# Twelve constant matmuls in TensorE's queue between the product of pair 1 and the second scores of pair 2

### Which function is being tuned?

```python
# attention, per head (causal):
log_D = where(ltr, log_f_cum[:, :, :, None] - log_f_cum[:, :, None, :] + ig[:, :, None, :], -inf)
D = exp(log_D - max_log_D)
C = (qh @ kh.T / sqrt(dh)) * D
h = (C / (max(abs(sum(C)), exp(-max_log_D)) + 1e-6)) @ vh      # then a norm per head
x = x + tanh(g_xattn[0]) * h_norm
# experts:
logits = relu(layernorm(x) @ rw1 + rb1) @ rw2 + rb2            # router, top 2 of 8, softmax
y = relu(disp @ ew1[e] + eb1[e]) @ ew2[e] + eb2[e]             # 1024 hidden units
x = x + tanh(g_ffn[0]) * sum_of_two(probs * y)
```

### Which lines change?

In body 2, TensorE gets twelve bf16 matmuls of the constant `tri` with itself, 512 columns each, into PSUM bank 5, whose contents nobody reads. They stand behind the second product of pair 1 and ahead of the second scores of pair 2. They wait once for `fm_ready`, which is raised when the transposed maxima that lay in bank 5 have been read, in body 0.

```diff
@@ -686,6 +686,14 @@
                 ins.then_inc(pfx_done, 1)
 
+            def busy_array(n):
+
+                pe.wait_ge(fm_ready, 1)
+                for q in range(n):
+                    pe.matmul(ps[:, 5, :].rearrange("p (a n) -> p a n", a=2), tri[:, 1, :],
+                              tri[:].rearrange("p a n -> p (a n)").unsqueeze(1).broadcast_to([P, 2, 2 * P]),
+                              start=True, stop=True)
+
             def body(j):
@@ -701,6 +709,8 @@
                 if has(j - 1):
                     pv(j - 1, 1)
                 hidden(j - 3, 6, 7)
+                if j == 2:
+                    busy_array(12)
                 if has(j):
                     scores(j, 1)
                 if has(j - 3):
```

### Where does the old version spend its time?

How to read it: one execution, slowest core, us unless ns; L and a number is a source line. 1 busy time by engine, 2 the same in 40 slices (tenths; PEclk the granted TensorE clock), 3 DMA queues, 4 the chain that set the end, 5 groups by cost and what they waited for, 6 DMA issues and landing times.

```text
span 482.4 us, 12349 instructions
## 1 busy us (share of the span) xinstructions
PE 429.6 (89%) x3206; PEld 379.1 (79%) x3207; DVE 292.1 (61%) x672; ACT 251.3 (52%) x501; POOL 221.9 (46%) x257
## 2 busy tenths in 40 slices
PE   3988799979998758599998999999899999999970
PEld 2767698869887634389987999999799999999970
DVE  2934757875888657286497545857855445555430
ACT  2557757755774560174584346648454444544430
POOL 1302553666676545404743754257744444443131
PEclk9999959996999979599999999999999999999986
DMA  8802333772316640654348332353322222212220
GB/s 243 268 0 94 113 107 131 283 86 72 132 47 192 158 89 3 228 175 120 52 122 276 58 62 43 98 124 51 44 42 34 44 44 42 35 33 33 25 24 11
DMA packets 44370, 46.33 MB, mean 96 GB/s; under 512 B 16704, under 2 KB 38848, under 8 KB 44208
## 3 DMA queue, kind: packets, MB, share of 16 engines
q1 hardware_dynamic: 35824, 35.66, 25.4%
q0 software_dynamic: 8512, 10.26, 13.0%
HBM read 36.24 MB, written 9.73 MB: 95 GB/s over the span
## 4 chain that ended last, share of the span: by engine, by line
PE 78%; DVE 5%; DMA 5%; issue 3%; ACT 3%; POOL 1%; another core or an unknown queue 1%; SPq 1%; DVEq 0%; POOLq 0%; ACTq 0%
PE ps L827 22%; PE ps L807 21%; PE ps L660 11%; PE ps L816 7%; PE ps L636 6%; PE ps L796 2%; PE ps L621 2%; PE ps L671 2%; PE ps L586 1%; DMA meta_s<-meta_tab 1%; DMA pairs<-in_x_dram 1%; DMA pairs<-xf_tab,meta_g 1%; PE ps L611 1%; PE ps L594 1%
## 5 line engine op out<-in xcount | busy, mean ns | idle before, releaser
L438 POOL TENSOR_TENSOR spare<-half 128x1 f32<-128x1 f32 x100 | 36.6, 366 | 148.6 <-ACT pairs L1369 57.8
L827 PE MATMUL ps<-w2h,hTh 128*128 x312 | 90.9, 292 | 3.3 <-DVE hTl L1168 3.2
L827 PE MATMUL ps<-w2h,hTl 128*128 x312 | 87.6, 281 | 0.0
L827 PE MATMUL ps<-w2l,hTh 128*128 x312 | 87.5, 281 | 0.0
L1465 POOL DMA_INDIRECT out_dram<-pairs,meta_s x39 | 66.3, 1700 | 23.4 <-POOL spare L438 17.9
L1369 ACT ACTIVATE pairs<-pairs,meta_s 128x256 f32<-128x256 f32 x39 | 19.9, 509 | 89.0 <-DVE pairs L1174 81.7
L827 PEld LDWEIGHTS ps<-w2h,hTh 128*128 128x128 f32 x312 | 59.3, 190 | 4.2 <-issue 4.2
L1159 DVE TENSOR_TENSOR pairs<-ps,b 128x512 f32<-128x512 f32 x78 | 50.2, 685 | 17.3 <-PE ps L816 17.3
L827 PEld LDWEIGHTS ps<-w2l,hTh 128*128 128x128 f32 x312 | 59.5, 191 | 0.0
L827 PEld LDWEIGHTS ps<-w2h,hTl 128*128 128x128 f32 x312 | 59.1, 190 | 0.0
L1364 ACT ACTIVATE hTh<-pairs 128x512 fp32r<-128x512 f32 x78 | 47.9, 632 | 19.7 <-DVE pairs L1159 19.6
(11 more groups left out here) (172 smaller groups left out, 851.8 us busy)
## 6 DMA issues: line engine op xcount, KB each, us to landing
pairs<-in_L_ffn_ew_dram SPq DMA_DIRECT2D x16, 1024.0 KB, 6.0
m_bc<-m_dram SPq DMA_DIRECT2D x14, 512.0 KB, 3.8
pairs<-in_ctx_dram SPq DMA_DIRECT2D x8, 256.0 KB, 5.9
pairs<-in_x_dram SPq DMA_DIRECT2D x8, 256.0 KB, 6.2
out_dram<-xr SPq DMA_DIRECT2D x8, 256.0 KB
xf_tab<-xf SPq DMA_DIRECT2D x8, 256.0 KB
hbuf<-in_L_ffn_rw_dram SPq DMA_DIRECT2D x1, 1024.0 KB
pairs<-in_L_ffn_eb_dram SPq DMA_DIRECT2D x1, 1024.0 KB, 6.9
```

Of the source, the lines that this page charges most:

```text
L438: step.inc(pool.tensor_tensor(spare[:], half[:, 0:1], half[:, 0:1], ALU.add))
L827: ins = pe.matmul(YP, t[:, m, :], w[:, bass.ds(place_of(code), 1), m, :].rearrange("p a n -> p (a n)"), start=first, stop=last)
```

### How long did it take before?

| | before |
|---|---|
| median of 3 runs | 483.23 us (480.79 to 484.64) |
| the profiled execution | 484.17 us |
| its span | 482.4 us |
| mean granted TensorE clock | 0.948 |
| PE busy | 429.6 us (89%) |
| DVE, ACT, POOL busy | 292.1, 251.3, 221.9 us |
| chain that ended last | PE 78%, DVE 5%, DMA 5%, issue 3%, ACT 3% |

### What happened to the run time?

Run time went down by 1.1%.

| | before | twelve matmuls |
|---|---|---|
| median, first comparison (20 executions each) | 484.78 us | 479.44 us |
| range | 478.94 to 487.53 | 474.04 to 484.66 |
| ratio | | 0.9889, interval 0.9862 to 0.9915 |
| span of the recorded profile | 482.4 us | 482.8 us |
| PE busy | 429.6 us | 433.4 us |

The kernel became 1.1% faster in this comparison. Executions of one kernel here differ by 2%, and the ratios leave out those that lie over 1.5% above the fastest of their kernel, so medians over all executions are given beside them where the two differ.

What follows compares the result with a forecast made beforehand. TensorE's time around the change was taken as set first by a wait for VectorE's weighting, then by its clock. Savings of 3.35 us plus up to 1.0, less about 1.3, net 3.0: 483.2 - 3.0 = 480.2 us, range 477.0 to 483.8.

Steps and rivals of the forecast that it cites:

- The gap takes them: TensorE before the second scores of pair 2: twelve matmuls take 2.8 of 3.02 idle us, adding nothing to the path.
- The clock stays full: TensorE behind the gap in body 2: the engine hardly stops, so its clock stays full instead of 0.50 until about 70 us.
- What it is worth in body 2: Body 2: product 1.45 plus router matmuls 1.90 is 3.35 us; scores and transposes up to 1.0 more; net about 3.0.
- the 1.3 us taken back: Body 2: about 1.3 us deducted, as transposes wait for normalized rows and ScalarE's decay holds the first ReLUs.
- The sum: Whole kernel: 483.2 - 3.0 = 480.2 us, 0.6% less.
- the likeliest class: Whole kernel: result within 1% of the kernel before, chance 0.70.
- The later stop stays: TensorE's later stop, ended by ScalarE, and its half-clock stretch after 108 us should stay.
- escape as the way past 1%: If the shift lets the later stop escape, the gain passes 1%; chance of faster by over 1% 0.22.
- The strongest way to a slower end: Gap in body 2: twelve at half clock take 5.6 us, hold scores 2.6 us: 485.8 us; slower by over 1% 0.08.

Runs made afterwards that it cites:

- the fastest execution: Second profiled execution of the kernel with the twelve full-width matmuls, no further edit: 473.34 us.
- the repeated comparison: The kernel with the twelve matmuls, no edit, run again against the kernel before: ratio 0.9936 (0.9890 to 0.9981), medians 479.81 against 481.47 us.
- the other profile: First recorded profile of the kernel with the twelve matmuls, no further edit, a long execution: 484.66 us.

### Why was the prediction right, and which term was off?

The main cause of the gain is that TensorE spends less time at half clock. Half-clock time is twice (1 - mean granted clock) times the span of an execution. Where it was recorded for both kernels side by side, the kernel before had 46.3 us of it in a run (25 executions), the one with the twelve matmuls 39.4 us (10 executions), 6.9 us less with a standard error of 2.4. Within each kernel, time rises by 0.39 us for each microsecond at half clock, so that is 2.7 us of the 2.9 us between the two means. In the same comparison twelve matmuls of 8 columns in the same place left 49.3 us and the kernel no faster (ratio 1.0055, 1.0005 to 1.0105), so it is their work in the array and not their place in the program that gains; six of full width left 41.3 us, twenty-four 30.3 (four executions) and, in another comparison, 33.9 us (seven).

- **The gap takes them.** Predicted: twelve fill 2.8 of the idle 3.02 us between the second product of pair 1 and the second scores of pair 2 at no cost. They took 2.75 us, with 0.43 us of idleness behind them in one profile. But the gap is there only where TensorE comes in time. In the fastest execution the product ended 1.7 us later than before and VectorE's weighting of pair 2, which releases the scores, at the same time: the twelve held the scores 1.2 us beyond it (60.87 against 59.69 us). In two profiles of other variants the product ended 6 to 7 us later (62.7 and 63.8 us, 56.6 before) and the weighting began only 3 to 4 us later (61.2 and 62.3 for 58.4 us): there the gap had closed. So the cost was not zero in every execution. Over many executions it does not stand out: less 0.39 us per half-clock microsecond, the repeated comparison leaves 463.4 us with the twelve and 463.6 before, with standard errors of 0.5 and 0.3.
- **The clock stays full.** Right in one profile of the changed kernel (1.00 throughout body 2), partly in the other, where it still fell for 3.4 us at 67.8 us. With twenty-four matmuls it stayed full in both profiles. In the four profiles without at least twelve wide matmuls in body 2 (none, six, twelve of 8 columns, twelve in body 4 instead) it fell each time, for 10 us in three and for 3.4 us in one. The assumption that it always holds was the weak one.
- **What it is worth in body 2.** Predicted 3.35 us on products and router matmuls, up to 1.0 more on scores and transposes, less 1.3 taken back for ScalarE's decay and the normalized rows: net 3.0. The stretch from the second scores of pair 2 to the first scores of pair 3 took 10.70 us before and 6.37 us where the clock held: 4.33 us less, of which scores and transposes 1.14, the product 1.57, the router matmuls 1.62. The mis-sized term is the 1.3 us taken back: the wait for ScalarE's decay took back 0.26 us, and the normalized rows nothing, as the scores came late. Where the scores came on time, in the other profile, the two waits behind them were 0.68 us for the normalized rows and 0.18 us ahead of the router matmuls. Counted from the start of VectorE's weighting, which takes in the 1.2 us that the scores were late, the fastest execution reached pair 3 after 8.77 us in place of 11.98: 3.2 us less. That this is near the predicted 3.0 is luck, two misses that cancel: too much taken back, and a delay of the scores set at zero. In the other profile, where the clock held only partly, it was 9.73 us, 2.25 us less; but the kernel with the twelve in body 4 instead, whose body 2 is unchanged, took 9.75 us in its profile, so those 2.25 us can't be put down to the twelve.
- **The sum.** 480.2 us predicted, 479.44 measured beside 484.78 of the kernel before: 5.3 us or 1.1% less by the medians (4.5 us by the means), not 3.0; repeated, ratio 0.9936 or 3.1 us. The forecast was a gain just inside 1%, and the likeliest class, within 1%, was not the one of the first comparison (0.9889). That the absolute time came nearer than the gain is luck: the three runs known then had a median 1.5 us below that of twenty. Whether there is more than 3 us in it stays open: the intervals of the two comparisons overlap (0.9890 to 0.9915), and how much half-clock time the kernel before had in the first one was not recorded.
- **The later stop stays.** Predicted as the usual case, with escape as the way past 1%. Before, TensorE stood idle 3.13 us for ScalarE near 105 to 108 us and then ran at half clock for 10 us. One profile of the changed kernel had 1.45 us and 6.8 us, the fastest execution had neither, and from the second scores of pair 3 (72.74 us) to the logits of the router that start at 141.00 us it took 68.3 us, in place of 75.87 to 150.52 = 74.7 us before. That is 6.4 us, more than the change gave in body 2. Whether the change brings this about is open: no experiment isolated it, and the kernel before also has executions of 476.0 us at a mean clock of 0.966 beside 486.2 us at 0.941.
- **The strongest way to a slower end** was that the twelve stand at half clock and hold the scores. No profile shows that. What overshoot costs was measured with twenty-four: 5.34 us in the queue, 2.6 us more than twelve up to the scores of pair 3 (11.65 against 9.06 us), 2.9 and 1.4 us above the kernel before at equal half-clock time. They gained it back by still less half-clock time and came out at 0.9834 (four executions) and 0.9927.
- **Where there is no gap** the same twelve, ahead of the second scores of pair 4, lay on the chain with 2.61 us and left half-clock time as it was (44.1 against 43.6 us). The ratio was 1.0005 (0.9973 to 1.0038), the medians 482.27 against 480.19 us: no gain, and a cost of 2.9 us at equal half-clock time (standard error 0.8).

The Trainium skill ("TensorE: Matmul & The Clock Gate", section "What's actually happening") says that a monitor of recent activity sets the clock, that it is one of two levels, and that its time base runs freely and is not tied to the kernel's start. The trace agrees on the levels, 0.50 and 1.00. The free-running part fits that executions of one program had their stretches in different places (67.8 to 71.2 us in one, none in body 2 in another), but no run here shows that it is the reason. The same page (section "Why this matters for your kernels") says that idle gaps between bursts of matmuls bring the clock down. The fall behind the gap of 3.02 us before agrees. The execution with 8 columns does not: TensorE was busy 3.00 of 3.00 us and the clock fell all the same; here the measurement decides.

### What carries over to other kernels?

Look for half-clock stretches behind a wait, and read their price from the same code at both clocks: the 4.35 us summed from rows at either level were 4.33 us in the trace. Then ask what else sets the start and the end of the stretch; here, in the one execution where the clock held, the scores came 1.2 us late and 3.2 us were left. Constant wide matmuls in a gap that the engine can't use pay by the half-clock time that they save, at 0.39 us for each microsecond in this kernel, less what they hold up when they end after the gap; where there is no gap they cost about their own length. When executions of one kernel differ by 2%, single profiles, here both extreme ones, can't show a gain of 3 us. Record the clock of both kernels side by side in every execution, and compare times and half-clock times over all of them, within one comparison.

### What was not expected of the hardware?

- A busy TensorE can lose its clock. In the profile with 8 columns the engine was busy all of 55 to 64 us, its last work products of 33 columns each behind a weight load and then the narrow matmuls, and the clock fell to 0.50 at 64.6 us for 10 us. With 24 matmuls of 512 columns at that point, after the same early half-clock stretch, it stayed at 1.00 in two profiles.
- Half-clock stretches move from execution to execution of the same program. The changed kernel has them near 37 to 41 us and 47 to 51 us in one profile and neither in its fastest (471.5 us of span); of all eight profiles, whose programs are the same up to body 2, six have both and two have neither.
- Half-clock time costs less than half its length: 0.39 us per microsecond over the whole kernel (standard error 0.03), 4.33 us for 10 us in body 2.
